# First mixer of a four-layer metaformer: the key-value products are masked by VectorE, between its taps, instead of by GpSimd

**Profiler page.** One profiled execution on the slowest core, in us unless ns is written; L12 is line 12 of the kernel. 1 busy time (PEld: TensorE's weight loads), 2 busy tenths in 40 slices (PEclk: granted clock), 3 DMA queues, 4 the chain that ended last, 5 costly groups with the idle time before them and its releaser, 6 DMA issues. The chain is left out here.

```text
span 592.0 us, 12009 instructions
## 1 busy us (share of the span) xinstructions
PE 512.2 (87%) x4781; PEld 265.2 (45%) x4781; DVE 372.8 (63%) x610; ACT 253.7 (43%) x487; POOL 208.5 (35%) x225
## 2 busy tenths in 40 slices
PE   5864999787999998488898768799999988999995
PEld 3513356664334443345642236345566454344441
DVE  4897499413847776469355663473777743757775
ACT  3631442134564434376268330555444323554441
POOL 4295000200008996430022000000799800009994
PEclk9985999788999999698779798799999998999999
DMA  3470000000069340061018451008843000098430
GB/s 49 104 188 22 1 1 2 1 1 2 1 155 213 107 108 1 27 188 32 6 15 200 88 139 39 1 2 187 179 108 103 7 1 1 5 199 199 107 91 19
DMA packets 49174, 42.89 MB, mean 72 GB/s; under 512 B 18735, under 2 KB 34095, under 8 KB 49118
## 3 DMA queue, kind: packets, MB, share of 16 engines
q1 hardware_dynamic: 48846, 41.86, 29.9%
q10 hardware_dynamic: 272, 0.26, 0.2%
HBM read 39.00 MB, written 0.98 MB: 68 GB/s over the span
## 5 line engine op out<-in xcount | busy, mean ns | idle before, releaser
L391 PE MATMUL ps<-xn,wu 64*64 64x512 f32 x1664 | 220.5, 610 | 0.9 <-ACT area L472 0.9
L653 DVE TENSOR_TENSOR area<-ps,area 128x512 f32<-128x512 f32 x192 | 123.8, 686 | 75.7 <-PE ps L391 72.5
L540 POOL TENSOR_TENSOR X<-X,area 128x512 f32<-128x512 f32 x69 | 88.1, 1277 | 223.5 <-DVE area L668 218.1
L472 ACT ACTIVATE area<-ps 128x512 f32<-128x512 f32 x192 | 104.3, 595 | 118.1 <-PE ps L391 118.1
L391 PEld LDWEIGHTS ps<-xn,wu 64*64 64x64 f32 x1664 | 89.3, 137 | 99.4 <-issue 51.6
L407 PE MATMUL ps<-area,wd 64*64 64x512 f32 x448 | 117.9, 603 | 9.6 <-DVE area L665 5.3
L416 PE MATMUL ps<-area,wd 64*64 64x512 f32 x448 | 117.5, 602 | 0.2
L1163 DVE SCALAR_TENSOR_TENSOR area<-area 128x544 f32<-128x544 f32 x108 | 75.4, 779 | 8.7 <-ACT area L797 8.7
L407 PEld LDWEIGHTS ps<-area,wd 64*64 64x64 f32 x448 | 30.4, 133 | 60.4 <-issue 22.4
L1114 POOL TENSOR_TENSOR sq<-area,hm 128x128 f32<-128x128 f32 x5 | 27.5, 5503 | 76.3 <-ACT area L1024 76.3
L668 DVE TENSOR_TENSOR area<-ps,spread 128x512 f32<-128x512 f32 x72 | 49.2, 683 | 5.0 <-PE ps L416 4.9
(11 more groups left out here) (267 smaller groups left out, 580.3 us busy)
## 6 DMA issues: line engine op xcount, KB each, us to landing
spread<-gates SPq DMA_DIRECT2D x112, 256.0 KB, 5.6
wu<-in_L_ffn_w SPq DMA_DIRECT2D x48, 128.0 KB, 2.9
wd<-in_L_ffn_w SPq DMA_DIRECT2D x12, 128.0 KB, 2.8
spread<-area SPq DMA_DIRECT2D x6, 181.0 KB, 2.9
area<-area SPq DMA_DIRECT2D x2, 448.0 KB, 3.5
wu<-in_L_ffn_W SPq DMA_DIRECT2D x4, 128.0 KB, 2.9
out<-X SPq DMA_DIRECT2D x4, 128.0 KB, 2.4
gates<-gT SPq DMA_DIRECT2D x6, 64.0 KB, 1.6
```

The source lines that it names most:

```text
L391: mm = nc.tensor.matmul(ps[cols, bank, :], wu[rows, wb, e, k, cols], xn[rows, g * CH:(g + 1) * CH], start=True, stop=True, tile_position=( ...
L472: nc.scalar.activation(act_s[:, half, :], ps[:, h1_bank(l, p, half), :], ACT.Silu)\
L540: nc.gpsimd.tensor_tensor(X[:, g * CH:(g + 1) * CH], X[:, g * CH:(g + 1) * CH], tmp[:, q % TR, :], ALU.add)\
L653: nc.vector.tensor_tensor(hid[:, u % HR, :], ps[:, half, :], act_s[:, half, :], ALU.mult)\
```

**Timings so far.**

| | before |
|---|---|
| time, median of 3 runs | 595.17 us (595.14 to 595.63) |
| the profiled execution, its own time | 594.05 us |
| span of its profile | 592.0 us |
| PE (TensorE) busy | 512.2 us, 87% |
| DVE (VectorE) busy | 372.8 us, 63% |
| ACT (ScalarE) busy | 253.7 us, 43% |
| POOL (GpSimd) busy | 208.5 us, 35% |
| mean granted TensorE clock | 0.924 |

**Reference program.**

```python
def _relu_linear_att(qkv):
    B, C, H, W = qkv.shape
    qkv = qkv.reshape(B, -1, 3 * DIM, H * W)
    q = jax.nn.relu(qkv[:, :, :DIM])
    k = jax.nn.relu(qkv[:, :, DIM:2 * DIM])
    v = qkv[:, :, 2 * DIM:]
    v = jnp.concatenate([v, jnp.ones_like(v[:, :, :1])], axis=2)
    vk = jnp.einsum('bhdn,bhen->bhde', v, k)
    out = jnp.einsum('bhde,bhen->bhdn', vk, q)
    out = out[:, :, :-1] / (out[:, :, -1:] + EPS)
    return out.reshape(B, -1, H, W)
qkv = _conv(x, qkv_w, qkv_b)
s3 = _conv(_conv(qkv, dw3_w, dw3_b, groups=C3, pad=1), pw3_w, pw3_b, groups=HEADS)
s5 = _conv(_conv(qkv, dw5_w, dw5_b, groups=C3, pad=2), pw5_w, pw5_b, groups=HEADS)
att = _relu_linear_att(jnp.concatenate([qkv, s3, s5], axis=1))
return _conv(att, proj_w, proj_b)
```

**Modification.** VectorE does all six maskings, reading PSUM directly: those of s = 0 after its taps of n = 9 (20 of the first 50 taps), those of s = 1 after the taps of n = 21 of chunk 1 (54 of the 60 later taps), those of s = 2 just before its `attend` of the same chunk. The copies of ScalarE, the masks of GpSimd, the buffer `kvs` and the waits on it go.

```diff
+MASK_AT = (9, 21)
-        kvs = take(J * KVW).rearrange("p (c a n) -> p c a n", c=NCH, a=2)
...
                 attend_products(pe, 0, ch)
-            pe.wait_ge(S("kvs_done"), 2)
             run_job(pe, 1)
...
-            pe.wait_ge(S("q_read"), 4)
-            pe.wait_ge(S("kvs_done"), 4)
             q_products(pe, 2, 0)
...
             attend_products(pe, 2, 0)
-            pe.wait_ge(S("kvs_done"), 5)
...
-            def read_kvm(s, ch):
-                act.wait_ge(S("kvm_done"), 2 * s + ch + 1)
-                if s:
-                    act.wait_ge(S("vkm_done"), 2 * s)
-                nc.scalar.activation(kvs[:, ch, :, :], kvm_out(s, ch), ACT.Copy).then_inc(S("kvs_done"), 1)
...
-        def conv0_gpsimd_kv(pool, s, chunks=range(NCH)):
-            for ch in chunks:
-                pool.wait_ge(S("kvs_done"), 2 * s + ch + 1)
-                if s:
-                    pool.wait_ge(S("numden"), 2 * s)
-                mask_kvm(nc.gpsimd, kvs[:, ch], ch).then_inc(S("vkm_done"), 1)
...
+            def mask_kvm(s, ch):
+                dve.wait_ge(S("kvm_done"), 2 * s + ch + 1)
+                if s:
+                    dve.wait_ge(S("numden"), 2 * s)
+                src = kvm_out(s, ch)
+                nc.vector.tensor_tensor(vkm[:, ch, :, 0:C], src[:, :, 0:C], hm2[:].unsqueeze(1).broadcast_to([P, 2, C]), ALU.mult)
+                nc.vector.tensor_tensor(vkm[:, ch, :, C:NDC], hm2[:, ::DIM].unsqueeze(1).broadcast_to([P, 2, HEADS]),
+                                        src[:, :, C:KVW].broadcast_to([P, 2, HEADS]), ALU.mult).then_inc(S("vkm_done"), 1)
...
                     tap(0, ch, n)
+                if n == MASK_AT[0]:
+                    dve.wait_ge(S("consts"), 3)
+                    mask_kvm(0, 0)
+                    mask_kvm(0, 1)
...
                         tap(t, ch, n)
+                    if ch == 1 and n == MASK_AT[1]:
+                        mask_kvm(1, 0)
+                        mask_kvm(1, 1)
             for ch in range(NCH):
                 attend(1, ch)
+            mask_kvm(2, 0)
             attend(2, 0)
-
-            dve.wait_ge(S("kvm_done"), 2 * 2 + 2)
-            mask_kvm(nc.vector, kvm_out(2, 1), 1).then_inc(S("vkm_done"), 1)
+            mask_kvm(2, 1)
             attend(2, 1)
...
-            conv0_gpsimd_kv(pool, 0)
-            conv0_gpsimd_kv(pool, 1)
-            conv0_gpsimd_kv(pool, 2, range(1))
```

More of the change, by code:

```diff
@@ L1064, in conv0_scalar @@
                 read_kv(0, ch)
-            for ch in range(NCH):
-                read_kvm(0, ch)
             build_diag(1)
@@ L1088, in conv0_scalar @@
             for ch in range(NCH):
-                read_kvm(1, ch)
-            for ch in range(NCH):
                 read_den(1, ch)
@@ L1093, in conv0_scalar @@
             read_kv(2, 0)
-            read_kvm(2, 0)
             read_den(2, 0)
@@ L1110, in nd_out @@
             return ps[:, bank:bank + 2, 0:4 * NDC].rearrange("p j (k n) -> p j k n", k=4)
[L1112 to L1116, removed]
         def conv0_gpsimd(pool):
```

**Effect.** New time over old: 0.9686, so faster.

| | before | after |
|---|---|---|
| time, median of 4 runs | 595.40 us (595.14 to 598.30) | 577.78 us (575.16 to 578.75) |
| ratio after to before, 95% interval | | 0.9686 (0.9642 to 0.9731) |
| span of the profile | 592.0 us | 575.4 us |
| mean granted TensorE clock | 0.924 | 0.938 |
| last update of X in the first mixer starts at | 138.68 us | 121.14 us |

By the medians 17.6 us were gained. The measured ratio, which is not that of the medians, makes it 18.7 us (0.0314 x 595.4), with 16.0 to 21.3 us as its interval, and so a time of 576.7 us (574.1 to 579.4 us). In the profiles the first mixer ends 17.54 us earlier, and the span is 16.6 us shorter.

A forecast was written before the change was run, and what follows sets the result against it. The prediction took the kernel to be bound, where the change acts, by a chain through GpSimd, held off while VectorE runs. Gains of 14.2 and 0.5 us gave 595.2 - 14.7 = 580.5 us; it predicted 580.3 us, between 577.5 and 583.0 us.

The forecast's parts named there:

- VectorE's 20th tap: First mixer, unconvolved scale: the key-value products of s = 0 are ready before this tap ends, at about 31 us.
- TensorE goes on without a stop: First mixer, after depthwise job 0: TensorE's 13.57 us of idleness at the first mask goes, about 13.6 us earlier.
- Both waits of VectorE: First mixer: VectorE's waits of 2.93 us for the denominators and 8.68 us for depthwise job 1 should vanish.
- the second place: Masks of s = 1, after the 54th late tap: tap ends at 93.5 us, products there at about 92.4 us, no wait.
- from these to the products with the queries: First mask of s = 2: loses the copy and a hand-over, half of TensorE's 1.08 us wait, 0.5 us gained.
- The first term: First mixer: the queries' products of s = 2 start at 97.9 us instead of 112.11 us, 14.2 us gained.
- The second term: First mixer, from the start of the queries' products of s = 2 to its key-value products: no gain counted, 0 us.
- The rival: Layers behind the mixer: lower TensorE clock, 3.5% over 450 us, costs 15.8 us, about 596.3 us; chance of slower 0.02.

**Why the mechanism was right and its size too small.**

**The cause.** The first mixer lost its time because GpSimd's multiplication by the head mask could not run while VectorE did its taps back to back. The first mask started at 28.79 us and ended at 52.04 us, 0.32 us after the tap that ended at 51.72 us (the row below, of the kernel before, 18.24 + 33.48); TensorE stood idle for 13.57 us, until 52.27 us, just behind the mask's second part, and VectorE itself waited 8.68 us afterwards for the TensorE work that came behind it. Doing the masks on VectorE in the middle of the taps moved the end of the mixer from 138.68 to 121.14 us. Two runs show that most of it hangs on the timing of the mask and not on the engine that makes it: with the masks on VectorE but behind the taps only 3.5 us of about 18 were gained (ratio 0.9941; medians 593.84 against 597.63 us), and with the masks left on GpSimd but VectorE pausing for about 1.1 us at two places 15.1 us were gained (ratio 0.9747; medians 582.37 against 597.63 us). The masks of s = 0 are the larger share: with them alone on VectorE 14.1 us were gained (ratio 0.9764; median 583.59 us).

```profile
18.24 33.48 DVE L1163 SCALAR_TENSOR_TENSOR area<-area 128x544 f32<-128x544 f32 x48
```

Five GpSimd masks in three kernels that started during taps (23.25, 3.01, 7.26, 1.91 and 3.53 us long) ended 0.31 or 0.32 us after the last tap, whether they had to wait for 1.6 or for 22.9 us; the same operation took 0.40 to 0.45 us with VectorE at rest. The Trainium skill, "SBUF — State Buffer", section "Who interferes with whom", says that a VectorE instruction with two SBUF inputs contends with a GpSimd instruction that reads SBUF, because its second input comes through the read interface that the two share. The trace agrees: the taps and the mask each read two operands in SBUF, and the first mask took 23.25 us beside the taps and the second, once they had ended, 0.41 us. That the held mask waits for this interface and not for something else that the taps occupy is not tested by a run.

**Steps that held.** VectorE's 20th tap comes after the key-value products, so that it does not wait there: forecast about 31 us, measured 30.45 us. TensorE goes on without a stop: its products with the queries of s = 0 start at 37.13 instead of 52.27 us, 15.1 us earlier where about 13.6 us were forecast. Both waits of VectorE vanish: they did. VectorE does not wait at the second place either: the products of s = 1 were done at 88.27 us and the masks began at 91.90 us. (They had been put at 92.4 us. TensorE won about four more microseconds, mostly by its clock: depthwise job 0 ended 1.5 us earlier, having begun 0.8 us earlier and run at a granted clock of 1.00 instead of 0.92; the products with the queries of s = 0 took 2.01 us instead of 3.69 us, at 1.00 instead of 0.50; and the job behind them began at full clock too.)

**The step that failed is the size of the sum.** The forecast was 580.3 us, between 577.5 and 583.0 us, from a gain of 14.7 us; the mixer gave 17.54 us. By the ratio of the runs the time is 576.7 us, 0.8 us under the lower end of the range; the median of the runs, 577.78 us, lies just inside it. The mixer's measured gain put into the sum gives 595.2 - 17.5 = 577.7 us, so the mis-sized terms bring the time down to that end, and the last microsecond lies within the ratio's interval (574.1 to 579.4 us) and has no cause shown. The terms:

| from the trace | forecast | measured |
|---|---|---|
| start of the queries' products of s = 2 earlier (112.11 to 95.95 us) | 14.2 us | 16.16 us |
| from there to its key-value products (8.38 to 7.62 us) | 0 | 0.76 us |
| from these to the products with the queries (1.76 to 1.16 us) | 0.5 us | 0.60 us |
| from there to the last update of X (16.43 to 16.41 us) | 0 | 0.02 us |
| sum | 14.7 us | 17.54 us |

The first term was the one that was mis-sized, by 1.96 us:

- The forecast let TensorE go on when both masks of s = 1 were done, 0.9 us after their start. It needs only the first of the two: 0.43 us (91.90 to 92.33 us). This makes 0.47 us.
- The division of s = 0 had a wait of 0.36 us between its two chunks, caused by the same late products, which the forecast left in. Its start to the next tap shrank from 2.96 to 2.49 us: 0.47 us.
- Two pairs of masks cost 0.57 us, not 0.9 us, since each of the four instructions begins 0.07 us before the one ahead of it ends: 0.33 us.
- The profiled execution began its taps at 16.42 instead of 16.81 us, because x came earlier. That is no effect of the change: 0.39 us.
- The products with the queries took 3.62 us, not 3.4 us: 0.22 us the other way. Some 0.5 us are left, to the overlap of instructions where waits went and to rounding; 0.1 us of it is the forecast's own, as 94.4 + 3.4 us are 97.8 and not 97.9 us.

The second term, put at nothing, measured 0.76 us. It goes with TensorE's clock: it was granted 0.87 in the stretch from 96 to 104 us, against 0.78 in the like stretch before (112 to 121 us). This can fall otherwise in another execution: for the instructions of the next stretch the clock was 0.81 in the kernel before, 0.82 in the changed one, 0.70 with the pauses and 0.69 with only s = 0 changed, a difference of 1.4 us. The Trainium skill, "TensorE: Matmul & The Clock Gate", section "What's actually happening", states that the array is clocked at 1.2 GHz or at 2.4 GHz, and that the slower is the default, which activity releases. The trace agrees: 0.50 after the idle stretches of 13.57 and 4.06 us, 1.00 in the dense ones.

**The rival.** The forecast's way to be wrong was that TensorE, without its idle stretch to rest in, would be granted a lower clock in the layers behind, by 3.5% over 450 us, 15.8 us in all; no row stood behind the 3.5%. It did not come. In the mixer the idle stretch had been followed by half clock and not by a better one, and behind the mixer the clock was alike: 0.97, 0.81, 0.95, 0.98 and 0.98 in five stretches of the kernel before (139, 240, 340, 440 and 540 us to the next, the last to 592 us), 0.98, 0.81, 0.95, 0.97 and 0.97 in those of the changed one (122, 223, 323, 423 and 523 us to the next, the last to the end). About 0.9 us were given back there in the profiled execution: the layer norms' reciprocals stand 97.09 and 95.70 us apart over the first feed-forward network (1.39 us gained), 55.59 and 56.74 us over the second mixer (1.15 us lost), and the last 215 us grew by 1.1 us. The runs with the masks late or with the pauses had 56.7 and 56.9 us for the second mixer as well, so the 55.59 us are likelier a matter of that one execution than of the masks. Two things that differ between executions may make the spread of 3.6 us among the runs of the changed kernel, and neither was tested. One is the clock: of 13 runs of the kernel before on one chip, the four with a mean clock of 0.920 or more took 594.2 to 596.9 us and the four with 0.915 or less 597.6 to 600.2 us. The other is the start: the two-operand taps began between 17.85 and 19.74 us in the five profiles, before any of the edits acts.

**What to carry to other kernels.**

Where a GpSimd instruction lasts many times as long as others of its shape, look at what VectorE does meanwhile: if it ends just behind a run of VectorE instructions with two operands in SBUF, its duration is likely a wait, and a pause of VectorE at that place shows it. A small operation on the critical path is then better put onto VectorE between two of the long ones, at a place where its input is surely there; even two pauses of VectorE of about one microsecond each bought 15.1 us of some 18. The place is worth a second look: in the changed kernel TensorE still waits 4.06 us for the masks of s = 1, whose products were done at 88.27 us while VectorE came to them at 91.90 us, and no run tried an earlier place. And a sum should end at the first unit that releases the next engine, not at the whole batch, and take out every wait with the same cause, the short ones too.

**What the runs showed that was not expected.**

The hold is not of one instruction but of the whole row of them. The first mask waited through about 33 taps of 0.70 us each (28.79 to 51.72 us) and never came in between two of them, though each tap is an instruction of its own; the mask of s = 1 in the run with only s = 0 changed waited through ten. Once the taps had ended, 0.31 or 0.32 us were enough each time.

VectorE's taps were not slowed by it: they went at 0.70 us each with GpSimd's mask pending (7.03 us for ten, 44.69 to 51.72 us) and without it (37.66 us for 54 in the changed kernel). That holds where the taps were there first. In the second mixer of the changed kernel GpSimd came first, and VectorE was the one held:

```profile
236.51 2.34 POOL L1360 TENSOR_TENSOR area<-area 128x1024 f32<-128x1024 f32 x1
```

```profile
236.18 0.41 DVE L1384 TENSOR_TENSOR area<-area 128x16 f32<-128x16 f32 x1
236.62 2.27 DVE L1386 TENSOR_TENSOR area<-area 128x16 f32<-128x16 f32 x1
```

Both VectorE rows are products of only 128x16 with two operands in SBUF. The second ended at 238.89 us, 0.04 us after GpSimd's, and took 2.27 or 2.28 us in all five profiles; the first took between 0.28 and 1.20 us, and ended within 0.04 us after the GpSimd product before this one each time. So a VectorE instruction put beside a long GpSimd one can pay as well.

Nor is all sharing bad. The row of GpSimd's additions in the feed-forward networks of the changed kernel (min/median/max ns):

```profile
L540 POOL TENSOR_TENSOR X<-X,area x69: 1262/1277/1289, 159.6 to 570.0; 128x512 f32<-128x512 f32 x69
```

All 69 of them took within 1.2% of their median, in layers where VectorE is kept busy mostly by instructions that take one operand from PSUM.
